# Scatters of a batch, and the work of the last batch's tail, at other places

### Which function is being tuned?

```python
h = x + xattn(layernorm(x), ctx)          # dots masked to j <= i + 512, softmax, @ Wout + bout
y = layernorm(h)
for r in "qkv":                           # _fff: 4 decisions, then one of 16 two-layer MLPs
    cur = 0
    for _ in range(4):
        cur = 2 * cur + 1 + (y . node_w[cur] + node_b[cur] >= 0)
    f[r] = relu(y @ w1[leaf] + b1[leaf]) @ w2[leaf] + b2[leaf]
out = h + softmax(f[q] @ f[k].T / 16) @ f[v]
```

### What does the change do?

All twelve scatters of a batch are issued at unit 0 of the next one, where three were issued at each of the units 0 to 3. The stages of the routing stand at other units, in the last full batch most of all. The split of the biases into three bfloat16 parts moves from behind the last attention into its last four units, with the load of the biases ahead of it. For the last batch the statistics follow each half of the output projection, and VectorE, not GpSimd, normalises and makes the positions. Fewer warming matmuls stand in the tail, and ten stand ahead of the last output projection. In the second block the last eight scatters stand three to four pairs apart, where they followed pair by pair.

```diff
--- before.py
+++ after.py
@@ -86,10 +86,12 @@
         self.d = {node: [("node",)], start: [("start",)], pos: [("pos",)]}
 
 
-ROUTES = {"batch": Route(12, 16, 17, 18, 19, 20, 22, 23, 27, {}),
-          "last": Route(6, 8, 9, 10, 11, 12, 13, 16, 18, {19: (0, 1), 24: (2, 3, 4), 25: (5, 6, 7), 26: (8, 9), 27: (10, 11)}),
+ROUTES = {"batch": Route(14, 16, 18, 19, 20, 21, 22, 23, 27, {}),
+          "last": Route(7, 9, 10, 11, 12, 13, 14, 16, 18,
+                        {19: (0, 1), 20: (2,), 21: (3,), 22: (4,), 23: (5,), 24: (6, 7), 25: (8, 9), 26: (10,), 27: (11,)}),
           "tail": Route(0, 1, 2, 3, 4, 5, 6, 7, 8, {})}
-LATE = {0: (0, 1, 2), 1: (3, 4, 5), 2: (6, 7, 8), 3: (9, 10, 11)}
+LATE_AT = 0
+BIAS_AT = (24, 25, 26, 27)
 
 
 def uses_d(more, where):
...
@@ -391,7 +394,7 @@
             carrier_p = sb1("carrier_p", [P, UNITS])
             bias_raw, bias_rem = rest[:, 0:BR * BW], flat(ctx_in[:, :, :])[:, 0:BR * BW]
             bias_p = [part.bitcast(BF16)[:, 0:BR * BW] for part in
-                      (flat(o_sb[:, :, :])[:, 0:N], flat(o_sb[:, :, :])[:, N:2 * N], pv_sb[:, :])]
+                      (work[:, BR * W1:BR * W1 + N], rest[:, N:2 * N], rest[:, 0:N])]
 
             raw_q, raw_kv, raw_out = shared[:, 0:512], shared[:, 512:1536], shared[:, 1536:2048]
             maskf = shared[:, 6016:6144]
@@ -501,13 +504,14 @@
                 for b in range(1, B - 1):
                     batch(("batch", b))
                 at = ("last", B - 1)
-                for g in range(1, G):
+                max_rows(at, 1)
+                sp.wait_ge(parts_done, 3 * B)
+                load(bias_raw, c_bias, bias_loaded)
+                for g in range(2, G):
                     max_rows(at, g)
                 for g in range(G):
                     sp.wait_ge(stacked[g], 16 * STACK * B)
                 load(work[:, 0:BR * W1], w1_tables, w1_loaded)
-                sp.wait_ge(parts_done, 3 * B)
-                load(bias_raw, c_bias, bias_loaded)
                 store(at)
                 sp.wait_ge(x1_stored, 16 * B)
 
@@ -539,10 +543,14 @@
                         last = pool.tensor_tensor(res[:, t, :], res[:, t, :], bias[:, :], ALU.add)
                     last.then_inc(res_done, 1)
 
-                def normalise_2(b):
+                def inverse_2(b):
 
                     pool.wait_ge(y_var, b)
                     pool.tensor_tensor(rstd2[:, :], ve2[:, :], half[:, :], ALU.pow).then_inc(y_rstd, 1)
+
+                def normalise_2(b):
+
+                    inverse_2(b)
                     pool.wait_ge(y_rstd, b)
                     for r in range(BR if b > 1 else 0):
                         pool.wait_ge(scattered[r], 16 * T * (b - 1))
@@ -612,7 +620,7 @@
                         if u == 2 * JT + 1:
                             residual(b)
                         if routed:
-                            for n in LATE.get(u, ()) if b > 1 else ():
+                            for n in range(BR * T) if b > 1 and u == LATE_AT else ():
                                 scatter(b - 1, n)
                             route("batch", b, u)
 
@@ -621,13 +629,12 @@
                     batch(("batch", b), True)
                 for u in range(UNITS):
                     causal(("last", B - 1), u)
-                    for n in LATE.get(u, ()):
+                    for n in range(BR * T) if u == LATE_AT else ():
                         scatter(B - 2, n)
                     if u == 2 * JT + 1:
                         residual(B - 1)
                     route("last", B - 1, u)
-                normalise_2(B)
-                positions(B)
+                inverse_2(B)
                 for n in range(T):
                     scatter(B, n)
 
@@ -812,19 +819,43 @@
 
                 def rlink(b, name, ins):
                     ins.then_inc(links, 1)
+                    rlinked(b, name)
+
+                def rlinked(b, name):
                     dve.wait_ge(links, len(ROUTE_LINKS) * (b - 1) + ROUTE_LINKS.index(name) + 1)
 
                 def stats_2(at, b):
 
-                    dve.wait_ge(d_done, RING_D.begin(at))
-                    for t in range(T):
-                        last = dve.bn_stats(st2[:, t, :], x1s[:, t, :])
-                    rlink(b, "stats", last)
+                    if at[0] != "tail":
+                        dve.wait_ge(d_done, RING_D.begin(at))
+                        for t in range(T):
+                            last = dve.bn_stats(st2[:, t, :], x1s[:, t, :])
+                        last.then_inc(links, 1)
+                    rlinked(b, "stats")
                     for t in range(T):
                         last = dve.bn_aggr(mv2[:, t, :], st2[:, t, :])
                     rlink(b, "aggregate", last)
                     dve.tensor_scalar(negmean[:, :], mv2[:, :, 0], -1.0, None, ALU.mult)
                     dve.tensor_scalar(ve2[:, :], mv2[:, :, 1], EPS, None, ALU.add).then_inc(y_var, 1)
+
+                def normalise_tail():
+
+                    dve.wait_ge(y_rstd, B)
+                    for r in range(BR):
+                        dve.wait_ge(scattered[r], 16 * T * (B - 1))
+                    for t in range(T):
+                        dve.tensor_scalar(y1[:, t, :], x1s[:, t, :], negmean[:, t:t + 1], rstd2[:, t:t + 1],
+                                          ALU.add, ALU.mult).then_inc(y_tail, 1)
+
+                def positions_tail(b):
+
+                    dve.wait_ge(page_set, b)
+                    dve.tensor_scalar(shift[:, :], rank_p[:, :], tile[:, 12:13], tile[:, 10:11], ALU.is_gt,
+                                      ALU.mult).then_inc(q_links, 1)
+                    dve.wait_ge(q_links, 1)
+                    dve.tensor_tensor(shift[:, :], shift[:, :], rank_p[:, :], ALU.add).then_inc(q_links, 1)
+                    dve.wait_ge(q_links, 2)
+                    dve.tensor_tensor(position[:, :], shift[:, :], onehot_p[:, :], ALU.mult).then_inc(pos_set, 1)
 
                 def decisions(at):
                     s = take(at, ("node",))
@@ -853,6 +884,8 @@
                     rlink(b, "step", dve.scalar_tensor_tensor(out=step, in0=start, scalar=had, in1=offset,
                                                               op0=ALU.subtract, op1=ALU.subtract))
                     dve.tensor_scalar(step_p, step, float(P), None, ALU.mult).then_inc(page_set, 1)
+                    if b == B:
+                        positions_tail(b)
                     dve.tensor_scalar(many, new, 0.0, None, ALU.is_gt)
                     rlink(b, "grown", dve.tensor_scalar(inside[:, :], slots_c, start, None, ALU.is_ge))
                     dve.scalar_tensor_tensor(out=inside[:, :], in0=slots_c, scalar=end, in1=inside[:, :],
@@ -876,6 +909,8 @@
                     b, plan = at[1], ROUTES[at[0]]
                     if u == plan.stats:
                         stats_2(at, b)
+                    if u == plan.norm and b == B:
+                        normalise_tail()
                     for key in plan.d.get(u, []):
                         if key == ("node",):
                             decisions(at)
@@ -888,9 +923,33 @@
                     if u == plan.page:
                         pages_of(at, b)
 
+                def split_bias(part):
+
+                    if part == 0:
+                        dve.wait_ge(bias_loaded, 16)
+                        dve.tensor_copy(bias_p[0], bias_raw).then_inc(bias_split, 1)
+                        dve.wait_ge(bias_split, 1)
+                        dve.tensor_tensor(bias_rem, bias_raw, bias_p[0], ALU.subtract).then_inc(bias_split, 1)
+                    elif part == 1:
+                        dve.wait_ge(bias_split, 2)
+                        dve.tensor_copy(bias_p[1], bias_rem).then_inc(bias_split, 1)
+                        dve.wait_ge(bias_split, 3)
+                        dve.tensor_tensor(bias_p[2], bias_rem, bias_p[1], ALU.subtract).then_inc(bias_split, 1)
+                    elif part == 2:
+                        dve.tensor_scalar(bias_p[0], bias_p[0], part_c[:, 0:1], None, ALU.mult).then_inc(bias_split, 1)
+                        dve.wait_ge(bias_split, 5)
+                        dve.scalar_tensor_tensor(out=bias_p[1], in0=bias_p[1], scalar=part_c[:, 1:2], in1=bias_p[0],
+                                                 op0=ALU.mult, op1=ALU.add).then_inc(bias_split, 1)
+                    else:
+                        dve.wait_ge(bias_split, 6)
+                        dve.scalar_tensor_tensor(out=flat(biases[:, :, :]), in0=bias_p[2], scalar=part_c[:, 2:3],
+                                                 in1=bias_p[1], op0=ALU.mult, op1=ALU.add).then_inc(bias_split, 1)
+
                 def attention(at, more, routed):
                     b = at[1]
                     for u in range(UNITS):
+                        if not more and u in BIAS_AT:
+                            split_bias(BIAS_AT.index(u))
                         here = unit_tiles(u, more)
```

(28 more changed lines are left out.)

### What does the profiler show before the change?

One profiled execution on the slowest core, in us unless ns is written; L12 is line 12 of the kernel. 1 busy time (PEld: TensorE's weight loads), 2 busy tenths in 40 slices (PEclk: granted clock), 3 DMA queues, 4 the chain that ended last, 5 costly groups with the idle time before them and its releaser, 6 DMA issues. The chain is left out here.

```text
span 1455.0 us, 22997 instructions
## 1 busy us (share of the span) xinstructions
PE 1234.7 (85%) x8328; PEld 649.8 (45%) x8328; DVE 862.9 (59%) x1364; ACT 706.7 (49%) x1490; POOL 533.2 (37%) x871
## 2 busy tenths in 40 slices
PE   5799988996997889789889978999877999758786
PEld 4233344352334435333443533353244566447675
DVE  4777676765685676677657766767332333236554
ACT  3065655653564565456446555656711444334433
POOL 3313112322433143242323323242615666575560
PEclk9599999998999999999999989999978999979999
DMA  3864481851424054233405422540304998634441
GB/s 112 105 224 103 68 261 39 146 149 44 60 41 134 1 73 84 77 45 55 128 8 66 88 80 32 68 106 2 145 14 162 329 270 257 197 103 133 138 127 48
DMA packets 125328, 157.17 MB, mean 108 GB/s; under 512 B 13248, under 2 KB 105888, under 8 KB 124704
## 3 DMA queue, kind: packets, MB, share of 16 engines
q1 hardware_dynamic: 115184, 129.47, 37.0%
q0 software_dynamic: 9216, 25.18, 5.8%
q10 hardware_dynamic: 816, 1.05, 0.2%
HBM read 59.31 MB, written 58.33 MB: 81 GB/s over the span
## 5 line engine op out<-in xcount | busy, mean ns | idle before, releaser
L775 DVE TENSOR_REDUCE rowmax<-ps_d 128x1 f32<-128x640 f32 (+3 forms) x512 | 506.9, 1019 | 163.9 <-PE ps_d L995 158.3
L654 ACT ACTIVATE shared<-ps_a 128x512 f32<-128x512 f32 (+1 forms) x1020 | 457.6, 522 | 284.4 <-PE ps_a L1014 280.1
L1014 PE MATMUL ps_a<-qs,ks 98*128 98x512 bf16 (+1 forms) x1020 | 284.1, 351 | 15.7 <-ACT shared L654 9.3
L1032 PE MATMUL ps_o<-shared,v_sb 128*17 128x512 f32 (+3 forms) x2048 | 238.2, 535 | 39.1 <-POOL shared L589 34.3
L992 PE MATMUL ps_d<-ks,qs 96*128 96x512 bf16 x512 | 207.6, 406 | 61.1 <-DVE rowmax L775 43.2
L1014 PEld LDWEIGHTS ps_a<-qs,ks 98*128 98x128 bf16 x1020 | 79.2, 99 | 227.1 <-ACT shared L654 136.0
L994 PE MATMUL ps_d<-ks,qs 96*128 96x128 bf16 (+3 forms) x512 | 160.8, 314 | 0.0
L586 POOL TENSOR_TENSOR carrier_p<-half 128x1 f32<-128x1 f32 x128 | 25.1, 196 | 349.0 <-ACT shared L654 348.7
L995 PE MATMUL ps_d<-maskb,identb 128*128 128x128 bf16 x512 | 117.0, 228 | 0.0
L1502 POOL DMA_INDIRECT rows<-sorted_out,place x96 | 90.9, 946 | 65.1 <-DVE v L318 31.3
L595 POOL TENSOR_TENSOR work<-rest,work 128x1024 bf16<-128x1024 f32 x24 | 51.1, 2129 | 162.6 <-DVE work L811 162.6
(11 more groups left out here) (167 smaller groups left out, 1661.7 us busy)
## 6 DMA issues: line engine op xcount, KB each, us to landing
ks<-work SPq DMA_DIRECT2D x192, 128.0 KB, 4.7
sorted_in<-zeros SPq DMA_DIRECT2D x8, 2304.0 KB, 10.9
y_in<-sorted_in SPq DMA_DIRECT2D x70, 256.0 KB, 4.1
sorted_out<-o_out SPq DMA_DIRECT2D x70, 256.0 KB, 4.3
qs<-work SPq DMA_DIRECT2D x192, 64.0 KB, 4.3
work<-in_x_dram SPq DMA_DIRECT2D x8, 512.0 KB, 5.9
ctx_in<-in_ctx_dram SPq DMA_DIRECT2D x8, 512.0 KB, 7.0
res<-in_x_dram SPq DMA_DIRECT2D x8, 512.0 KB, 5.0
```

The costliest lines, as they stand in the source:

```text
L654: act.activation(probs[:, u % 3, h, c:N], a_slot(own, ("e", u, h))[:, c:N], ACT.Exp, scale=SCALE1).then_inc(a_done, 1)
L775: dve.tensor_reduce(rowmax[:, h // HG, t, h % HG:h % HG + 1], s[:, 0:N + P * (t + 1)], AX.X, ALU.max, negate=True).then_inc(d_done, 1)
L1014: pe.matmul(s[:, c:N], ks[0:SK + 2, HG * g + h, tiles(jt)], qs[0:SK + 2, HG * g + h, c:N], start=True, stop=True).then_inc(a_full, 1)
L1032: mm = pe.matmul(ps_o[32 * h:32 * h + VW, c:N], v_sb[:, jt, HG * g + h, :], probs[:, u % 3, h, c:N], start=(jt == 0), stop=(jt == JT - 1))
```

### How long did it take before?

| | |
|---|---|
| time, median of 3 runs (lowest to highest) | 1464.07 us (1455.94 to 1465.54) |
| profiled execution: its time, its span | 1456.72 us, 1455.0 us |
| PE busy | 1234.7 us (85%) |
| DVE busy, ACT busy, POOL busy | 862.9, 706.7, 533.2 us |
| granted PE clock, mean | 0.935 |
| PE idle before L1032 (probabilities by values), ended by POOL L589 (causal mask) | 34.3 us |
| scatters, L310: count, mean of one | 96, 981 ns |
| scatters in a row, start to start (961.05, 962.31, 963.57 us) | 1.26 us |

### Faster or slower?

The kernel now needs 3.7% less time.

The kernel after takes 1407.97 us (median of 4 runs, 1404.86 to 1409.12) against 1462.28 us of the kernel before on the same chip; the ratio is 0.963, with a 95% interval of 0.9592 to 0.9668. The profiled execution took 1408.57 us, its span is 1406.8 us, 48.2 us shorter than that of before. PE is busy 1231.4 us (88%), nearly as long as before, at a mean granted clock of 0.941.

The account below looks back on a forecast made before the run. PE was taken to bound the attention stage, busy 115.41 of 131.58 us per batch. Gains of 35 us (five batches), 9 us (tail) and about 1 us (slot loop) gave 1464 - 45 = 1419 us, range 1403 to 1440.

Parts of the forecast that it names:

- 7 us for each of the five batches: Attention, batches with late scatters: issuing all twelve at unit 0 makes the mask timely; 7 us each, 35 us for five.
- the lower bound: Attention, gain per batch: the lap without late scatters took 128.39 us against 131.58, only 3.2 us less.
- The clearing of the sorted array: Attention, lap without late scatters: it shared the DMA queues at 145 GB/s with this clearing.
- The upper bound of 9.0 us: Attention, gain per batch: PE's stall and the lower clock behind it (PE busy 115.41 against 113.10) sum to 9.0 us.
- The tail: 9 us forecast: Tail, one chain: moving the bias split, overlapping statistics and making positions on VectorE give 9 us.
- The three parts of the forecast: Tail: bias split 6.5 us, half of 1.40 us of statistics hidden, positions about 2 us less on VectorE.
- The forecast's fear: Tail: fewer warming matmuls drop the clock; with twelve scatters delaying rstd and loads, about 1480 us; slower 0.02.
- The slot loop: 1 us of gain forecast: Slot loop: spreading its eight scatters gives about 1 us, since PE there mostly runs behind other limits.
- The strongest way to be slower: Attention: twelve scatters in a row delay rstd and next loads beyond the hole; with a tail clock drop, about 1480 us; 0.02.

### Why was the prediction right, and what in it was not?

The forecast was 1419 us with 1403 to 1440 us as its range; 1407.97 us were measured. The direction, the place and the mechanism were right. The sum was 9 us too small against the kernel before on the same chip (45 us forecast, 54.3 measured by the medians; 48.2 in the two profiled executions, where the one of the kernel before was among its fastest). That the profiled pair comes within 3.2 us of the forecast is in part luck: the attention gave 5.2 us more than forecast, the output projection 3.0 that weren't in the sum and the tail 3.3 more, while the slot loop gave 3.0 less and the third block took back 5.3.

**The main cause** is the order of GpSimd's instructions at the head of five batches. Six scatters, started 1.26 us apart, stood between rstd (the inverse deviation for the next batch's layer norm), for which GpSimd had idled 17.7 us, and the causal mask that PE waits for. The kernel before with nothing changed but all twelve scatters at unit 0 took 1416.05 us against 1460.93, ratio 0.9734, and from batch 1 to the last residual sum it was 41.0 us shorter; the whole change shortens that stretch by 43.1 (40.2 and 3.0 us by its two parts). PE's wait for the mask fell from 34.3 to 2.0 us. With six scatters kept late, but behind the masks, the kernel was still 36.6 us faster than before by the medians, and that stretch 31.8 us shorter, so it was the place ahead of the mask that cost most, not the time at which the transfers end. The Trainium skill, TensorE: Matmul & The Clock Gate, Part 1, Architectural detail, says that GpSimd's queue keeps strict order; the trace agrees, with PE standing 6.7 us while a mask whose input had been there for 6 us waited behind six scatters.

**The term that was mis-sized: 7 us for each of the five batches, 35 us in all.** It measured 8.2 us each (41.0 by five). The step that failed is the lower bound, "only 3.2 us less". It compared the lap of batch 1 (from its rstd to the next batch's), 128.39 us without late scatters, with a stretch of 131.58 us, and that stretch was cut 3.2 us too long: from rstd to rstd the lap is 128.39 us too, so the bound would have been zero. It was no bound at all. The lap of batch 1 is slow for its own reasons, and it stayed at 129.2 us. At its end PE idled 4.7 us, and 5.3 in the kernel after, because VectorE waited for the rows of the next batch, whose load is issued behind one of 2 MB that only this batch has and took 10.8 us, not 5.7 (that the one comes of the other was not tried). And PE waited 3.0 us for a transfer of qs, which a later lap did not. The clearing of the sorted array, which the prediction had named, is over in the first half of the lap, where only this second wait lies. The upper bound of 9.0 us, the stall of 6.7 and 2.3 of lower clock behind it, was the better number, though its 2.3 came from the same wrong cut: with the scatters moved alone, three of the four laps measured gained 8.7 to 9.2 us, 2.0 to 2.5 of them in PE's busy time. The first of the four gained 5.0 us, about its own shorter stall of 5.4: the hole at the end of batch 1 lies just ahead of it, so that with the scatters moved alone the first 10 us of that lap still had a granted clock of 0.73, and PE's busy time in it did not fall (112.7 us before, 113.1 with them moved). The clock behind the stall is seen in the matmuls themselves: eight that take 1.05 us elsewhere, at a granted clock of 1.00, took 1.91 after it, at 0.50. The Trainium skill, TensorE: Matmul & The Clock Gate, Part 1, ties the clock to how busy PE has been, with two levels, 1.2 and 2.4 GHz; the two durations agree with that.

**The tail: 9 us forecast, 12.3 measured, and 3.0 more ahead of it that were not in the sum.** The three parts of the forecast came about as stated, read between the same events in the two profiled executions: from the last residual sum to the statistics 6.4 us less (the split of the biases), from there to rstd 0.6, from the page step to the end of the last cast 2.0 (4.3 us now and 6.3 before). Two parts were put at nothing. VectorE now normalises in GpSimd's place: from rstd to the first transpose it takes 1.65 us, where it took 3.38, which brings 1.7. And the transposes and the warming matmuls behind them ran at a granted clock of 0.50 to 0.52, after PE had idled 5.8 us; now they run at 1.00, after 0.5 us, and the decisions start 1.5 us sooner behind the first transpose. Neither was changed alone. With the split alone put back into the kernel after, the tail took 26.55 us instead of 17.37: 9.2 us and not 6.5, since PE idled 6.9 us and the transposes and the decisions then ran at the lower clock, 2.0 us longer. The forecast's fear that fewer warming matmuls would drop the clock in the tail did not come true: the granted clock there rose from 0.89 to 1.00. But the decisions, which kept the full clock before with the split and thirty-two warming matmuls, lost it in that run with sixteen. The output projection was left out of the sum: ten warming matmuls ahead of it hold the clock (granted 1.00 instead of 0.61, its 24 matmuls take 3.14 us instead of 5.21), and in the one execution without them the stretch was 3.0 us longer again.

**The slot loop: 1 us of gain forecast, none shown.** The eight scatters, spread out in this loop, were to give 1 us. In the profiled pair the loop was 2.0 us longer, but it took 142.2 to 147.4 us in seven kernels with either placing, and one with the scatters spread had 142.7. What moves it was not settled.

**The third block was not in the sum and took back 5.3 us in the profiled pair.** Its code is the same. It took 185.7 to 186.0 us in three kernels with the tail of before and 188.2 to 191.2 in four with the tail of after, and the difference is PE's busy time (133.6 and 139.0 us) at a granted clock of 0.90 and 0.87. Why the clock is lower there was not tried, and that it comes of the change is not shown.

**The strongest way to be slower**, twelve scatters in a row that delay rstd and the loads of the next batch, did not come: the twelfth ends some 10 us before the variance is there, in the kernel after and with the scatters moved alone. The rest of the change, with the routing's stages at other units, shifts PE's waits (43.2 to 29.9 us for the row maxima, 0.5 to 11.4 for the count of pages) and leaves the time of the attention where the scatters alone put it, within 1 us.

### What carries over to other kernels?

An engine that executes its list in order delays whatever stands behind a wait, so look at what an engine has queued between an instruction that it idles for and the next one that the busiest engine needs: work that is ready should stand ahead of the idle time or behind the urgent instruction. When a gain is bounded by comparing two laps, cut both at the same event, and check that the undisturbed lap has no wait of its own. A hole in PE's work costs more than its length where the clock falls behind it: 2.0 to 2.5 us more here for a hole of 6.7. And a few matmuls of no use can be worth their time in front of a chain that PE waits through: ten of them brought 3.0 us here.

### What did the runs show that I had not expected?

The same slot loop took between 142.2 and 147.4 us in seven kernels, and the same third block between 185.7 and 191.2 us: 5 us each way in code that was not touched, as much as the smaller parts of this change. A part worth 2 or 3 us can be judged here only in its own stretch of the trace, not by the kernel's time.
